# A macaron block on eight cores: another order of the steps, and other pairs on ScalarE and VectorE

### What is the reference?

```python
def ffn(x, gate_w, gate_b, w1, b1, w2, b2):         # 8 experts, top 2
    scores = x @ gate_w + gate_b
    topk_s, topk_i = jax.lax.top_k(scores, 2)
    comb = zeros_like(scores).at[arange(n)[:, None], topk_i].add(topk_s)
    h = maximum(einsum('nd,edh->neh', x, w1) + b1, 0.0)
    return einsum('ne,ned->nd', comb, einsum('neh,ehd->ned', h, w2) + b2)

def attn(x, u, w, tmk, tmv, tmr, Wk, Wv, Wr, Wo, bo):
    x_sh = x shifted by one token
    k = (x*tmk + x_sh*(1-tmk)) @ Wk.T
    v = (x*tmv + x_sh*(1-tmv)) @ Wv.T
    r = sigmoid(x*tmr + x_sh*(1-tmr)) @ Wr.T
    # over the tokens: q = max(u+k, w); e1 = exp(-w-q); e2 = exp(u+k-q)
    #                  a = e1*a + e2*v; b = e1*b + e2; wkv = a / b
    return (wkv * r) @ Wo.T + bo

x = x + 0.5 * ffn(layernorm(x))
x = x + attn(layernorm(x))
x = x + 0.5 * ffn(layernorm(x))
```

### What does the change do?

The list `NORM_ON_ACT` and the list `ORDER` are replaced. No function changes. By the two lists, the jobs are handled like this:

| | before | after |
|---|---|---|
| `sum` | 1 3 4 6 8 9, 20 23 25 30 31 | 2 3 4 5 6 7 8, 21 24 27 31 |
| `wa` | 0 5 7 10 11 12 13 14 15, 17 18 19 21 22 24 26 | 0 9 10 11 12 13 14 15, 16 17 19 20 22 23 30 |
| `waD` | 2, 16 27 28 29 | 1, 18 25 26 28 29 |
| `add` | 0 5 7 10 11 12 13 | 0 1 11 14 15, 17 19 20 |
| `join` | 2 14 15, 16 18 21 22 24 26 27 28 29 | 9 10 12 13, 18 22 25 26 28 29 30 |
| `acc` | 17 19 | 16 23 |

```diff
-NORM_ON_ACT = [('0', 2), ('0', 3), ('1', 1), ('1', 2), ('L', 2), ('L', 3)]
+NORM_ON_ACT = [('0', 2), ('0', 3), ('L', 0), ('L', 1), ('L', 3)]
 
 ORDER = """
-zero.0 zero.1 store.0 stat0.0 mom0.0 gatew.0 rstd0.0 w1hi.0 w1lo.0 norm0.0 yT0.0 hi0.0 lo0.0 w1hi.1 stat0.1 score0.0
-w1lo.1 upA.0 mom0.1 rstd0.1 up.2 up.0 w1hi.2 w1hi.3 w1lo.2 sc0.0 b2hi.0 norm0.1 relu.2 up.4 b2lo.0 w1lo.3 relu.0 yT0.1
-best0.0 down.2 comb0.0 hi0.1 vectors.0 relu.4 cs0.0 up.6 waD.2 cT0.0 stat0.3 down.0 fold.2 cC0.0 relu.6 stat0.2 lo0.1
-mom0.2 bias0.0 join.2 down.4 wa.0 mom0.3 neg0.3 rstd0.2 up.7 neg0.2 xb0.0 sum.4 fold.0 score0.1 relu.7 down.6 sh0.2
-sc0.1 rstd0.3 norm0.2 best0.1 add.0 up.1 comb0.1 sum.6 up.5 relu.1 sh0.3 cs0.1 cT0.1 yT0.2 statL.0 cC0.1 down.7 hi0.2
-momL.0 norm0.3 lo0.2 rstdL.0 bias0.1 down.1 wa.7 xb0.1 normL.0 up.3 sum.1 relu.5 fold.7 y2T.0 score0.2 y2.0 relu.3
-sc0.2 diffP.0 best0.2 down.5 x1b.0 add.7 mix_v.0 mix_k.0 up.14 down.3 mix_r.0 wa.5 wrh.0 kv.0 comb0.2 relu.14 sum.3
-fold.5 yT0.3 dec.0 up.8 add.5 statL.1 x1b.1 up.10 hi0.3 momL.1 up.12 rstdL.1 cs0.2 ev.0 lo0.3 scanB.0 normL.1 scanA.0
-down.14 relu.10 score0.3 relu.8 wa.14 down.10 sc0.3 tanh.0 fold.14 rcp0.0 rsum.0 relu.12 cT0.2 y2T.1 up.15 cC0.2
...
-stat1.3 cT1.1 down.26 cC1.1 best1.2 wa.19 mom1.3 comb1.2 rstd1.3 bias1.1 up.30 xb1.1 wa.26 cs1.2 norm1.3 down.24
-acc.17 relu.30 fold.26 yT1.3 down.28 hi1.3 wa.24 join.26 lo1.3 up.27 acc.19 score1.3 relu.27 fold.24 up.29 waD.28
-sc1.3 join.24 up.25 relu.29 best1.3 comb1.3 relu.25 cs1.3 fold.28 down.27 cT1.2 down.29 waD.27 cC1.2 join.28 bias1.2
-down.30 waD.29 fold.27 xb1.2 fold.29 sum.30 down.23 join.27 cT1.3 up.31 cC1.3 store.2 join.29 sum.23 bias1.3 down.25
-relu.31 xb1.3 store.1 down.31 sum.25 sum.31 store.3
+zero.0 zero.1 stat0.0 mom0.0 vectors.0 rstd0.0 w1hi.0 w1lo.0 norm0.0 gatew.0 yT0.0 hi0.0 lo0.0 w1hi.1 upA.0 stat0.1
+score0.0 mom0.1 w1lo.1 up.0 rstd0.1 sc0.0 up.2 w1hi.2 w1hi.3 w1lo.2 b2hi.0 relu.0 best0.0 norm0.1 up.4 relu.2 w1lo.3
+comb0.0 yT0.1 down.0 relu.4 stat0.2 cs0.0 mom0.2 cT0.0 down.2 hi0.1 rstd0.2 b2lo.0 stat0.3 cC0.0 wa.0 lo0.1 mom0.3
+bias0.0 wrh.0 rstd0.3 neg0.2 xb0.0 neg0.3 up.6 up.5 sum.2 sh0.2 sh0.3 fold.0 score0.1 relu.6 down.4 sc0.1 norm0.2
+best0.1 add.0 up.1 comb0.1 relu.5 sum.4 cs0.1 down.6 relu.1 cT0.1 up.3 sum.6 cC0.1 bias0.1 yT0.2 relu.3 down.1 statL.0
+norm0.3 momL.0 xb0.1 down.3 rstdL.0 negL.0 waD.1 hi0.2 up.7 lo0.2 shL.0 fold.1 sum.3 normL.0 down.5 x1b.0 relu.7 add.1
+y2T.0 up.10 up.12 y2.0 sum.5 diffP.0 relu.10 mix_r.0 down.7 mix_k.0 relu.12 mix_v.0 kv.0 sum.7 tanh.0 dec.0 score0.2
+yT0.3 statL.1 down.12 sc0.2 momL.1 best0.2 rstdL.1 hi0.3 comb0.2 negL.1 wa.12 ev.0 down.10 up.14 lo0.3 shL.1 scanA.0
+cs0.2 normL.1 fold.12 score0.3 up.8 scanB.0 wa.10 join.12 rcp0.0 y2T.1 rsum.0 relu.14 up.13 fold.10 rsumC.0 sc0.3
...
+cT1.1 rstd1.3 down.26 add.20 cC1.1 wa.30 store.0 cs1.2 bias1.1 norm1.3 waD.26 fold.30 up.24 yT1.3 down.28 xb1.1 hi1.3
+fold.26 relu.24 lo1.3 add.17 join.26 up.29 waD.28 score1.3 up.25 join.30 relu.29 fold.28 sc1.3 best1.3 cT1.2 up.27
+comb1.3 down.29 cC1.2 relu.25 acc.23 cs1.3 join.28 cT1.3 down.25 cC1.3 relu.27 waD.29 add.19 bias1.2 down.21 waD.25
+fold.29 xb1.2 fold.25 down.24 sum.21 up.31 sum.24 join.29 join.25 bias1.3 down.27 relu.31 xb1.3 store.2 down.31 sum.27
+store.1 sum.31 store.3
 """
```

More of the change, by code:

```diff
@@ L57 @@
-x2.2 dec.3 down.21 stat1.2 mom1.2 tanh.3 wa.21 fold.18 up.23 neg1.2 rstd1.2 scanB.3 cT1.0 down.17 ev.3 sh1.2 rcp1.3
-scanA.3 down.20 join.22 yT1.2 cC1.0 norm1.2 fold.21 hi1.2 r.3 relu.19 lo1.2 bias1.0 join.18 up.24 up.26 rcp0.3 cs1.1
-relu.23 xb1.0 wa.17 join.21 rr.3 up.28 wkvr.3 x1b.3 relu.24 score1.2 o.3 sum.20 relu.26 down.19 sc1.2 x2.3 relu.28
-stat1.3 cT1.1 down.26 cC1.1 best1.2 wa.19 mom1.3 comb1.2 rstd1.3 bias1.1 up.30 xb1.1 wa.26 cs1.2 norm1.3 down.24
-acc.17 relu.30 fold.26 yT1.3 down.28 hi1.3 wa.24 join.26 lo1.3 up.27 acc.19 score1.3 relu.27 fold.24 up.29 waD.28
@@ new lines @@
+yT0.3 statL.1 down.12 sc0.2 momL.1 best0.2 rstdL.1 hi0.3 comb0.2 negL.1 wa.12 ev.0 down.10 up.14 lo0.3 shL.1 scanA.0
+cs0.2 normL.1 fold.12 score0.3 up.8 scanB.0 wa.10 join.12 rcp0.0 y2T.1 rsum.0 relu.14 up.13 fold.10 rsumC.0 sc0.3
+rcp1.0 y2.1 r.0 relu.8 cT0.2 diffP.1 down.14 best0.3 rr.0 cC0.2 join.10 relu.13 comb0.3 bias0.2 mix_k.1 down.8 x1b.1
+wa.14 mix_v.1 wkvrP.0 xb0.2 kv.1 mix_r.1 cs0.3 sum.8 tanh.1 o.0 fold.14 dec.1 up.9 x2.0 add.14 down.13 stat1.0 relu.9
+ev.1 mom1.0 wa.13 statL.2 up.11 rstd1.0 down.9 momL.2 scanB.1 rstdL.2 norm1.0 up.15 relu.11 wa.9 scanA.1 fold.13 yT1.0
@@ new lines @@
+cT0.3 normL.2 hi1.0 fold.9 down.11 cC0.3 lo1.0 relu.15 r.1 rcp1.1 join.13 y2T.2 bias0.3 up.18 y2.2 rcp0.1 join.9 up.20
+diffP.2 xb0.3 wa.11 down.15 rr.1 relu.20 mix_r.2 wkvrP.1 mix_k.2 score1.0 tanh.2 mix_v.2 wa.15 kv.2 sc1.0 best1.0
+fold.11 o.1 relu.18 fold.15 add.11 comb1.0 down.20 x2.1 dec.2 stat1.1 up.22 add.15 mom1.1 statL.3 down.18 rstd1.1
+wa.20 ev.2 momL.3 up.16 negL.3 rstdL.3 norm1.1 relu.22 scanB.2 yT1.1 shL.3 down.22 x1b.2 cs1.0 hi1.1 scanA.2 normL.3
+lo1.1 r.2 rcp1.2 relu.16 y2T.3 score1.1 y2.3 rcp0.2 up.23 wa.22 diffP.3 up.19 sc1.1 rr.2 relu.23 up.17 mix_k.3 fold.22
@@ new lines @@
+mix_v.3 relu.19 kv.3 wkvrP.2 mix_r.3 relu.17 best1.1 waD.18 o.2 dec.3 comb1.1 cT1.0 fold.18 down.19 x2.2 stat1.2
+fold.20 down.17 mom1.2 ev.3 rstd1.2 scanB.3 up.21 cC1.0 wa.19 wa.17 cs1.1 norm1.2 down.16 join.22 rcp1.3 tanh.3
+bias1.0 yT1.2 join.18 scanA.3 down.23 hi1.2 wa.16 lo1.2 r.3 rcp0.3 x1b.3 fold.19 up.30 up.26 wa.23 xb1.0 fold.17 rr.3
+relu.21 wkvr.3 score1.2 acc.16 relu.30 o.3 up.28 x2.3 relu.26 sc1.2 down.30 stat1.3 relu.28 best1.2 mom1.3 comb1.2
+cT1.1 rstd1.3 down.26 add.20 cC1.1 wa.30 store.0 cs1.2 bias1.1 norm1.3 waD.26 fold.30 up.24 yT1.3 down.28 xb1.1 hi1.3
```

### What did one profiled run look like?

One profiled execution on the slowest core, in us unless ns is written; L12 is line 12 of the kernel. 1 busy time (PEld: TensorE's weight loads), 2 busy tenths in 40 slices (PEclk: granted clock), 3 DMA queues, 4 the chain that ended last, 5 costly groups with the idle time before them and its releaser, 6 DMA issues. The chain is left out here.

```text
span 80.2 us, 2000 instructions; the slowest of 8 cores (79.2 to 80.2 us)
## 1 busy us (share of the span) xinstructions
PE 74.6 (93%) x586; PEld 71.5 (89%) x586; DVE 67.8 (85%) x264; ACT 61.6 (77%) x188; POOL 47.6 (59%) x105
## 2 busy tenths in 40 slices
PE   4988999999999999999999999999999999999910
PEld 4967998999999999999999989989989999999900
DVE  0267689998999999999999999979979887878890
ACT  6124986779986999979999899899799998831400
POOL 6640517964563838928958269586992268579500
PEclk9999999999999999999999999999999999999999
DMA  0779800000000000000000000000000100000222
GB/s 24 137 188 308 311 13 0 12 0 0 0 0 0 4 0 8 4 0 0 0 0 4 8 0 0 0 0 0 0 0 8 65 4 0 0 0 0 82 60 66
DMA packets 2235, 2.62 MB, mean 33 GB/s; under 512 B 384, under 2 KB 1840, under 8 KB 2224
## 3 DMA queue, kind: packets, MB, share of 16 engines
q1 hardware_dynamic: 1728, 2.23, 8.8%
q10 hardware_dynamic: 496, 0.26, 1.8%
HBM read 1.96 MB, written 0.52 MB: 31 GB/s over the span
## 5 line engine op out<-in xcount | busy, mean ns | idle before, releaser
L1079 PE MATMUL O<-w_f,H 128*128 128x128 f32 x252 | 33.3, 277 | 0.0
L1079 PEld LDWEIGHTS O<-w_f,H 128*128 128x128 f32 x252 | 30.9, 192 | 0.5
L650 ACT ACTIVATE H<-Z,pack 128x256 f32<-128x256 f32 x63 | 26.4, 506 | 2.6 <-PE Z L1053 2.4
L1049 PE MATMUL Z<-y_hi,w_hi 128*128 128x256 f32 x62 | 19.1, 308 | 0.0
L606 ACT ACTIVATE S<-O,comb 128x128 f32<-128x128 f32 x64 | 18.8, 416 | 0.3 <-PE O L1079 0.3
L1053 PE MATMUL Z<-y_lo,w_hi 128*128 128x256 f32 x62 | 17.6, 285 | 0.0
L1050 PE MATMUL Z<-y_hi,w_lo 128*128 128x256 f32 x62 | 17.4, 281 | 0.0
L541 POOL TENSOR_TENSOR fold<-S 128x256 f32<-128x256 f32 x19 | 14.1, 742 | 4.7 <-ACT S L606 4.3
L1049 PEld LDWEIGHTS Z<-y_hi,w_hi 128*128 128x128 f32 x62 | 11.7, 189 | 0.1
L1053 PEld LDWEIGHTS Z<-y_lo,w_hi 128*128 128x128 f32 x62 | 11.6, 188 | 0.2
L1050 PEld LDWEIGHTS Z<-y_hi,w_lo 128*128 128x128 f32 x62 | 11.8, 190 | 0.0
(11 more groups left out here) (129 smaller groups left out, 154.5 us busy)
## 6 DMA issues: line engine op xcount, KB each, us to landing
w_f<-w SPq DMA_DIRECT2D x1, 512.0 KB, 6.7
X<-x SPq DMA_DIRECT2D x3, 128.0 KB, 6.4
out<-OUT SPq DMA_DIRECT2D x3, 128.0 KB, 1.8
att_T<-att_w SPq DMA_DIRECT2D x1, 320.0 KB, 6.5
w_f<-w SPq DMA_DIRECT2D x2, 128.0 KB, 4.1
w_f<-w SPq DMA_DIRECT2D x1, 256.0 KB, 5.9
X<-x ACTq DMA_DIRECT2D x1, 128.0 KB, 4.5
out<-OUT SPq DMA_DIRECT2D x1, 64.0 KB, 1.6
```

Source lines behind the costliest of these rows:

```text
L650: last = nc.scalar.activation(h_slot(j)[:, n], z, ACT.Relu, bias=b1_col[:, e:e + 1])
L1049: nc.tensor.matmul(z, w1_hi[:, e], y_hi[f][:, n], start=True, stop=False)
L1079: last = nc.tensor.matmul(out_bank(j, b)[:, b * P:(b + 1) * P], h_slot(j)[:, b * P:(b + 1) * P], w2_f[:, e], start=True, stop=True)
```

### How long did it take before?

| | before |
|---|---|
| time, median of 3 runs | 82.07 us (82.07 to 82.22) |
| the profiled execution | 81.95 us |
| its span on the slowest core | 80.2 us (79.2 to 80.2 over the cores) |
| PE busy, matmuls | 74.6 us, 93%, 586 |
| VectorE (DVE) busy | 67.8 us, 85% |
| ScalarE (ACT) busy | 61.6 us, 77% |
| GpSimd (POOL) busy | 47.6 us, 59% |
| granted TensorE clock, mean by core | 0.993 to 1.000 |

### Faster or slower?

The kernel now needs 0.75% less time.

| | before | after |
|---|---|---|
| time, median of 20 runs each | 82.22 us | 81.52 us |
| ratio, 95% interval | | 0.9925 (0.9901 to 0.9948) |
| the profiled execution, span of its slowest core | 80.2 us | 79.5 us |
| spans over the cores | 79.2 to 80.2 us | 78.6 to 79.5 us |
| TensorE, VectorE, ScalarE, GpSimd busy | 74.6, 67.8, 61.6, 47.6 us | 74.6, 68.6, 60.1, 46.8 us |

The change makes the kernel faster by 0.75%, about 0.6 us.

The account below looks back on a forecast made before the run. TensorE was taken to set the pace: 82.07 us less 0.3 us recovered where its stream thins, and nothing from start or tail, gave 81.8 us, 8 times in 10 between 80.9 and 82.9 us.

Parts of the forecast that it names:

- The tail: End of the kernel: the last chain keeps its form, so nothing is gained there.
- The thin stretch from 50 to 60 us: TensorE's stream, nine matmuls fewer than from 20 to 30 us, worth 1.0 us; a third recovered, 0.3 us.
- less work on ScalarE: Last FFN: norms of some 1.2 us leave ScalarE, busy 9.2 of 10 us from 50 to 60, bringing relief there.
- VectorE's heavier start: First half of first FFN: 1.9 us more VectorE work against 1.1 us idle, first attention 0.8 us later; 82.9 us.
- The start: Beginning of the kernel: nothing is taken as recovered there.

### Why was the prediction right, and which of its steps were not?

The change made the kernel faster, as forecast: 81.52 us where 81.8 was predicted, in a range of 80.9 to 82.9. The forecast was a gain of 0.3 us on 82.07 us; measured beside each other, before took 82.22 us, and the gain was 0.6 to 0.7 us. That the sum came as near as it did is partly luck: it had one gain of 0.3 us, and there are two gains of about 0.6 us each, less a loss of about 0.5 us.

The main cause of the measured outcome is that two waits behind 51 us went away. TensorE no longer waits for the third unit's tiles, which shortens the way from the attention of the third unit to that of the last from 8.12 to 7.54 us. And VectorE's last chain no longer waits for GpSimd's last join, which shortens the way from there to the end from 15.83 to 15.20 us. With the order of before up to 51 us and that of after behind it, the kernel took 0.9923 of the time before (0.9881 to 0.9966), as much as the full change (0.9925); the other way round it took 1.0064 (1.0021 to 1.0106).

- **The tail was put at nothing, "two folds, two joins, a bias sum and eight weighed sums" as before. This step failed.** The last chain has the same steps, but what it waited for was GpSimd's last join, and that is earlier now. GpSimd stood idle for 1.14 us ahead of the last unit's gate weights with a pair ready to fold; with only that fold moved ahead, the kernel before took 0.9916 of its time (0.9883 to 0.9949), and the way from the last attention to the end fell from 15.83 to 15.31 us. That is 0.5 us, and the full change has 15.20. The wait was there to be read in the chain that ended last in the trace of before, whose last 10 us ran over GpSimd's folds and joins and not over TensorE; the prediction looked at the number of steps and not at what they waited for.
- **The thin stretch from 50 to 60 us was said to give back a third of 1.0 us, 0.3 us. The place was right and the size too small.** The time in which TensorE had no matmul to start, estimated from the spacing of dense stretches, grew by 0.59 us from 54 to 62 us before and by 0.06 us after, and from 50 to 60 us the trace counts 84 matmuls for 78.
- **The reason given for that, less work on ScalarE, did not hold by itself.** ScalarE was busier there after (9.75 of 10 us) than before (9.24). What counted is what TensorE has to do between its turn (transpose) of the third unit's normed tiles and the up-projection that needs their high and low halves, which ScalarE and VectorE make meanwhile. Before it was 0.55 us of work against a chain of 1.3 us over these two engines; after, a down step of 0.9 us stands there too. With the turn put behind that down step, and nothing else changed, the kernel after took 1.0012 of the time before (0.9979 to 1.0046): the gain was gone, with all pairs and norms as in after. But a part of the reason may stand. In the kernel before ScalarE normed these tiles until 57.69 us, 0.12 us ahead of the turn, and in the kernel after VectorE has them ready by 57.21 us. Whether the turn could have stood a down step earlier with this norm still on ScalarE wasn't tried.
- **VectorE's heavier start was named as the way to a slower kernel: the first attention 0.8 us later, and nothing to win it back.** It came 0.5 us later in the traced executions, the second unit's 1.1 us later, so the mechanism was there. Nothing to win it back was wrong: 0.7 us came back between the second unit and the third (9.36 us for 10.09), and the part behind 51 us won 1.2 us (0.58 and 0.63). With the order of after up to 51 us and that of before behind it the kernel was 0.5 us slower (1.0064), so the full change carries a loss of some tenths in its first part.
- **The start was put at nothing, and no run speaks against that.** TensorE had 0.2 us less unfilled time at 8 us, but with the first up-projection alone moved ahead of the first scores the kernel took 1.0006 (0.9965 to 1.0046), and the span of its median core, averaged over the executions, was 80.04 us where before had 80.01.

What stays open is how much the first part costs in the full change. With the old second part behind it, the median core's span was 0.43 us above before (uncertainty 0.13), a seam between the two orders included. With the new second part and only the turn moved back, it was 0.24 us above before, although the stretches behind the third unit add up to 0.31 us less; that leaves 0.55 us for the first part. So 0.4 to 0.6 us is an estimate from these spans, and with it the gains of 1.2 us come down to the measured 0.6 to 0.7. In the traced executions themselves only 0.3 us of loss is seen, and the last weighed sum ends 0.87 us earlier. Open is also whether the loss can be had back: the kernel with the old first part and the new second was no faster than the full change. Its median core's span fell by 0.77 us, and not by 1.2; no run shows where all of the rest goes.

### What carries over to other kernels?

When every engine walks a fixed list, count for each hand-over (here turn, high half, low half, next matmul) the work that the waiting engine has in between, and compare it with the length of the chain; busy shares of the engines don't show it. Read at the end of the kernel which engine the last chain waits for, and look there for an idle stretch with ready work behind it: one moved fold took 0.44 us off the median core's span here, where the whole new order behind 51 us took off 0.77. Work that a list puts behind a wait is late together with it, so a wait on one engine can cost more by way of another: with the turn moved, TensorE's next up step came 0.47 us later, VectorE waited for 0.83 us, and the last attention came 0.9 us later. Where single traced executions differ by a few tenths at their start, compare stretches between marks, or average the spans of all cores over many executions.

### What did the runs show of the hardware?

- The stretches between marks repeat to some hundredths of a us from run to run as long as the order is the same (8.12 us in before and both runs with the fold moved; 15.30 and 15.31 us in the latter two), while the times of one kernel lie from 81.71 to 82.53 us in most of its executions, and the start up to the third unit's attention takes 53.76 to 54.02 us. So a trace tells differences of 0.1 us that the times don't.
- Moving a turn delayed all that stood behind it in its engine's list. The Trainium skill's page "TensorE: Matmul & The Clock Gate", section "The mechanism", says that matmuls start and end in program order without reordering, and the trace with the turn moved agrees: the down step at 57.72 us runs first and the turn starts at 58.62 us, though the tiles to be turned were ready by then (their norm is made from 56.6 to 57.2 us).
- An add of two 128x256 float32 operands took 0.73 us on GpSimd and 0.41 us on VectorE, 1.8 times as long. The Trainium skill's "GPSIMD Engine Reference", section "4.1 Engine selection", puts it at about twice, which this agrees with; in the tail, where GpSimd was waited for, it is what each fold and join costs.
